# Carry and h moved to ScalarE, sums of g moved behind the second evacuation, low parts divided anew

## The edit

In the steady loop: the carry (the last column of each scan) is copied by ScalarE ahead of `to_h` and no longer by VectorE behind the scan. VectorE makes `sum1` and `sum2` behind evacuation 1 and `sum4` behind the first half of norm 1. ScalarE does `to_h(c+1, 3)` ahead of norm 3 and `norm2(b)` ahead of `to_h(c+2, 0)`. In the start-up: the low parts of Wb's quarters 2 and 3, of x's blocks 2 and 3 and of the first chunk's pieces go from GpSimd to VectorE; the Wc quarters are loaded in another order; rhs is quantized through one output tile `rb` and five input tiles with `csr` used four times; its steps are spread further into the first two chunks; the first two integer matmuls go from ahead of piece 0 to ahead of piece 3 of chunk 1.

```diff
+        rb = sbt("rb", [128, D], BF16)
-        RS = [csr[:], Z[2], Z[3], Tb, Aq, csr[:], Z[2], Z[3]]
-        SC = [gb[:], ST[1], ST[2], ST[3]]
+        RS = [csr[:], Tb, Aq, Z[2], Z[3], csr[:], csr[:], csr[:]]
+        SC = [gb[:], ST[1], ST[3], ST[2]]
...
# TensorE
                 for c in range(NCH - 1):
                     mm1(c + 1, 3)
                     if c == 1:
-                        mm3(0, 0)
-                        mm3(0, 1)
+                        scale_row()
                     for r in range(5):
+                        if c == 1 and r == 3:
+                            mm3(0, 0)
+                            mm3(0, 1)
                         prod(c, r)
...
# VectorE, scan
-                        e.wait_ge(g_pl, 7 * c - 1 + g // 2)
-                        e.wait_ge(v_car, 4 * c - 3 + g)
+                        lo_done(e, c - 1, 6 + g // 2)
+                        e.wait_ge(a_car, 4 * c - 3 + g)
...
-                    e.wait_ge(v_scan, 2 * n + 2)
-                    e.tensor_copy(car[:, 2 * g:2 * g + 2].unsqueeze(2),
-                                  G[:, 2 * g:2 * g + 2, CT - 1:CT]).then_inc(v_car, 1)
...
# VectorE, new in the start-up
+                def x_lo(m):
+
+                    e.wait_ge(a_xh, m + 1)
+                    e.tensor_tensor(xl[:, (m - 2) * 1024:(m - 1) * 1024], XT[m % 2][:],
+                                    xh[:, (m - 2) * 1024:(m - 1) * 1024], OP.subtract).then_inc(v_xl, 1)
+
+                def g_lo(r):
+
+                    e.wait_ge(a_ph, r + 1)
+                    e.tensor_tensor(piece(al, r), PSRC[r], piece(ah, r), OP.subtract).then_inc(v_pl, 1)
...
+                w_lo(2)
...
                 scan(0)
+                wc_sums(0)
+                w_lo(3)
                 scan(1)
-                wc_sums(0)
+                wc_sums(1)
+                x_lo(2)
+                x_lo(3)
                 scan(2)
...
# VectorE, steady loop
                 for c in range(1, NCH - 1):
                     a, b = 2 * c, 2 * c + 1
                     scan(4 * c + 7)
+                    evac(c, 0)
+                    if c == 1:
+                        rhs_clip(7)
+                    evac(c, 1)
+                    sum1(c + 1)
+                    sum2(c + 1)
+                    evac(c, 2)
                     if c == 1:
                         mm3_evac(0)
-                    evac(c, 0)
-                    sum1(c + 1)
-                    sum2(c + 1)
-                    evac(c, 1)
-                    evac(c, 2)
                     evac(c, 3)
-                    sum4(c + 1)
                     evac(c, 4)
                     norm1_t(a)
+                    sum4(c + 1)
                     norm1_r(a)
                     mm3_evac(a - 1)
                     evac(c, 5)
...
# ScalarE, to_h
-                    e.wait_ge(v_car, 4 * c + g + 1)
+                    e.wait_ge(v_scan, 8 * c + 2 * g + 2)
+                    e.copy(car[:, 2 * g:2 * g + 2].unsqueeze(2), G[:, 2 * g:2 * g + 2, CT - 1:CT]).then_inc(a_car, 1)
+                    e.wait_ge(a_car, 4 * c + g + 1)
...
# ScalarE, steady loop
                     a, b = 2 * c, 2 * c + 1
+                    to_h(c + 1, 3)
                     if c > 1:
                         norm3(a - 2)
-                    to_h(c + 1, 3)
...
-                    g_hi(c + 1, 0)
-                    g_hi(c + 1, 1)
+                    for r in range(4):
+                        g_hi(c + 1, r)
+                    norm1(a)
                     if c == 1:
                         norm3(0)
-                    g_hi(c + 1, 2)
-                    g_hi(c + 1, 3)
-                    norm1(a)
                     g_hi(c + 1, 4)
                     norm2(a)
                     g_hi(c + 1, 5)
...
                     norm1(b)
                     norm3(a - 1)
+                    norm2(b)
                     if c + 2 < NCH:
                         to_h(c + 2, 0)
-                    norm2(b)
+                    scale_q(b)
                     if c + 2 < NCH:
                         to_h(c + 2, 1)
-                    scale_q(b)
-                    if c + 2 < NCH:
                         to_h(c + 2, 2)
```

More of the change, by code:

```diff
@@ L148, in build_nc @@
         st_y = sems("st_y0 st_y1 st_y2 st_y3")
-        g_iota, v_id, v_set, a_lam, v_om, a_wh, v_wl, g_wl = sems("g_iota v_id v_set a_lam v_om a_wh v_wl g_wl")
+        g_iota, v_id, v_set, a_lam, v_om, a_wh, v_wl = sems("g_iota v_id v_set a_lam v_om a_wh v_wl")
         v_T, a_ch, v_cl = sems("v_T a_ch v_cl")
@@ L155, in build_nc @@
         ld_rT = sems("ld_rT0 ld_rT1")
-        a_xh, g_xl, p_m1, v_scan, v_car, a_h, v_S, a_ph, g_pl = sems(
-            "a_xh g_xl p_m1 v_scan v_car a_h v_S a_ph g_pl")
+        a_xh, g_xl, v_xl, p_m1, v_scan, a_car, a_h, v_S, a_ph, g_pl, v_pl = sems(
+            "a_xh g_xl v_xl p_m1 v_scan a_car a_h v_S a_ph g_pl v_pl")
         g_xc, g_xb, p_m2, v_z, v_s1, v_t, a_s1, v_r1 = sems("g_xc g_xb p_m2 v_z v_s1 v_t a_s1 v_r1")
@@ L171, in stq, with xl_done, lo_done @@
             return ST[n].rearrange("p (k f) -> p k f", k=NDT)[:, k0:k1, :]
+        def xl_done(e, m):
+            if m in (2, 3):
+                e.wait_ge(v_xl, m - 1)
+            else:
+                e.wait_ge(g_xl, m + 1 if m < 2 else m - 1)
+        def lo_done(e, c, n):
+            if c == 0:
+                e.wait_ge(v_pl, n)
+            else:
+                e.wait_ge(g_pl, 7 * (c - 1) + n)
         with nc.Block() as blk:
@@ L178, in load_xT @@
                         e.wait_ge(a_xh, m - 1)
-                        e.wait_ge(g_xl, m - 1)
+                        xl_done(e, m - 2)
                     e.dma_start(XT[m % 2][:], xTd.ap()[m]).then_inc(ld_xT[m % 2], 16)
@@ L184, in load_x @@
                         e.wait_ge(a_xh, i + 1)
-                        e.wait_ge(g_xl, i + 1)
+                        xl_done(e, i)
                     elif i >= 2:
@@ L193, in load_wc @@
                 def load_wc(n):
[L195 to L198, removed]
+                    if n:
+                        e.wait_ge(v_wl, (0, 2, 4, 3)[n])
                     e.dma_start(SC[n], wcTd.ap()[n]).then_inc(ld_wc[n], 16)
@@ L210, in load_r @@
                     elif j >= 5:
-                        e.wait_ge(a_rq, j - 4)
+                        e.wait_ge(a_rq, (1, 6, 7)[j - 5])
                     e.dma_start(RS[j], bass.AP(rhsTd, j * 128 * D, [[D, 128], [1, D]])).then_inc(ld_r[j], 16)
@@ L221, in turn_r @@
                     e.dma_start_transpose(qrs[:].rearrange("p (k f) -> p k f", k=NDT)[:, :, j * 128:(j + 1) * 128],
-                                          qT[j % 2][:]).then_inc(ld_rT[j % 2], 16)
+                                          rb[:]).then_inc(ld_rT[j % 2], 16)
                 def turn_q(i):
@@ L227, in turn_q @@
                         e.wait_ge(p_m3, 2 * (i - 2) + 2)
-                    else:
-                        e.wait_ge(ld_rT[i], 64)
                     e.wait_ge(v_q, i + 1)
@@ L244, in _ @@
                     e.dma_start(ST[n], wbTd.ap()[n]).then_inc(ld_wb[n], 16)
+                load_wc(0)
                 load_xT(2)
                 load_xT(3)
-                load_wc(0)
                 load_wc(1)
+                load_wc(3)
+                load_wc(2)
+                e.dma_start(bcr[:], bass.AP(bcd, 0, [[0, 128], [1, D]])).then_inc(ld_bc, 16)
                 load_x(0)
-                load_wc(2)
-                load_wc(3)
-                e.dma_start(bcr[:], bass.AP(bcd, 0, [[0, 128], [1, D]])).then_inc(ld_bc, 16)
                 load_r(0)
@@ L259, in _ @@
                 e.dma_start(gam, bass.AP(gad, 0, [[0, 128], [1, D]])).then_inc(ld_g, 16)
[L260 to L266, removed]
+                for j in range(1, 5):
+                    load_r(j)
+                turn_r(0)
+                load_r(5)
+                turn_r(1)
+                turn_r(2)
                 turn_r(3)
+                load_x(2)
+                load_xT(6)
                 turn_r(4)
-                for c in range(NCH - 1):
+                load_xT(7)
+                turn_q(0)
+                turn_r(5)
+                load_r(6)
+                load_x(3)
+                turn_r(6)
+                load_r(7)
+                turn_q(1)
+                turn_r(7)
+                for c in range(1, NCH - 1):
                     if c > 1:
@@ L272, in _ @@
                     load_x(2 * c + 2)
-                    if c == 0:
-                        turn_r(5)
                     if c + 3 < NCH:
@@ L278, in _ @@
                         store_y(0)
-                    if c == 0:
-                        turn_r(6)
                     if c + 3 < NCH:
                         load_xT(2 * c + 7)
-                    if c == 0:
-                        turn_r(7)
                     turn_q(2 * c)
-                    if c:
-                        store_y(2 * c - 1)
+                    store_y(2 * c - 1)
                     load_x(2 * c + 3)
@@ L312, in x_lo @@
```

(123 more changed lines are left out.)

## The computation

```python
lam = sigmoid(log_lambda_raw)
x_b = einsum('btd,ed->bte', x, Wb) + bb
h[t] = lam * h[t-1] + (1 - lam) * x_b[t]            # linear recurrence over t
z = layernorm(einsum('btd,ed->bte', h, Wc) + bc + x) * gamma + beta
x = layernorm(x + z)
ls = max(|x|, axis=2) / 127 ; rs = max(|rhs|, axis=0) / 127
acc = round(x / ls) @ round(rhs / rs)               # integer values within +-127
y = layernorm(x + acc * ls * rs)
```

## Baseline

| | us |
|---|---|
| median of 3 runs | 1796.77 (1793.48 to 1858.98) |
| the profiled execution | 1807.24 (span of its slowest core, 6: 1805.4) |
| busy on core 6: TensorE | 1618.9 (90%) |
| VectorE | 1295.2 (72%) |
| ScalarE | 938.9 (52%) |
| GpSimd | 786.6 (44%) |
| granted TensorE clock, cores 0 to 5 | 0.935 to 0.938 of full speed |
| cores 6 and 7 | 0.904 and 0.903 |

### Its profile

How to read it: one execution, slowest core, us unless ns; L and a number is a source line. 1 busy time by engine, 2 the same in 40 slices (tenths; PEclk the granted TensorE clock), 3 DMA queues, 4 the chain that set the end, 5 groups by cost and what they waited for, 6 DMA issues and landing times.

```text
span 1805.4 us, 30994 instructions; the slowest of 8 cores (1788.7 to 1805.4 us)
## 1 busy us (share of the span) xinstructions
PE 1618.9 (90%) x9864; PEld 1006.8 (56%) x9864; DVE 1295.2 (72%) x2060; ACT 938.9 (52%) x1666; POOL 786.6 (44%) x424
## 2 busy tenths in 40 slices
PE   7569998988888998999998888898999999999864
PEld 6345556655555665556665555665556665556621
DVE  6996667777667777666777767777766777866755
ACT  5375555555455455555455554545545545545535
POOL 4543444544443554443454444355434355434430
PEclk9799999999999998888999999997888997888987
DMA  9262122221212222112222121222221222221212
GB/s 284 89 128 60 50 80 71 77 82 59 76 48 83 71 76 81 55 48 82 71 77 82 54 72 59 82 70 78 68 67 48 82 71 77 71 64 48 69 32 64
DMA packets 107007, 135.69 MB, mean 75 GB/s; under 512 B 79712, under 2 KB 79712, under 8 KB 105952
## 3 DMA queue, kind: packets, MB, share of 16 engines
q1 hardware_dynamic: 106560, 133.72, 25.0%
q10 hardware_dynamic: 288, 0.01, 0.0%
HBM read 81.27 MB, written 33.55 MB: 64 GB/s over the span
## 4 chain that ended last, share of the span: by engine, by line
PE 33%; DVE 28%; ACT 17%; issue 17%; POOL 2%; DVEq 1%; DMA 1%; ACTq 1%; SPq 0%; POOLq 0%
PE psa L399 14%; PE psb L431 14%; DVE gS L549 6%; DVE pool L616 5%; PE psc L452 5%; DVE pool L646 3%; DVE stats L624 3%; ACT junk L875 3%; DVE pool L642 3%; ACT gS L835 2%; DVE pool L592 2%; ACT ah L851 2%; POOL al L320 2%; ACT pool L885 2%; ACT pool L896 1%
## 5 line engine op out<-in xcount | busy, mean ns | idle before, releaser
L320 POOL TENSOR_TENSOR al<-gS,ah 128x512 bf16<-128x512 f32 x160 | 220.3, 1377 | 827.9 <-ACT ah L851 827.8
L431 PE MATMUL psb<-wsh,ah 128*128 128x512 bf16 x896 | 259.5, 417 | 119.7 <-DVE pool L589 113.7
L835 ACT ACTIVATE gS<-gS,small 128x256 f32<-128x256 f32 x256 | 139.2, 591 | 329.2 <-DVE car L557 329.2
L399 PE MATMUL psa<-xh,wbh 128*128 128x256 bf16 x1984 | 253.0, 284 | 20.4 <-DVE gS L549 20.4
L431 PE MATMUL psb<-wsl,ah 128*128 128x512 bf16 x896 | 259.2, 416 | 5.7 <-DVE wsl L518 5.7
L452 PE MATMUL psc<-qrs,qT 128*128 128x512 bf16 x1008 | 243.7, 398 | 10.3 <-DMA qT<-qb 6.1
L399 PE MATMUL psa<-xh,wbl 128*128 128x256 bf16 x1984 | 250.6, 282 | 0.0
L399 PE MATMUL psa<-xl,wbh 128*128 128x256 bf16 x1984 | 250.0, 282 | 0.0
L431 PE MATMUL psb<-wsh,al 128*128 128x512 bf16 x896 | 249.9, 405 | 0.0
L399 PEld LDWEIGHTS psa<-xh,wbh 128*128 128x128 bf16 x1984 | 201.7, 102 | 64.7 <-issue 26.5
L431 PEld LDWEIGHTS psb<-wsh,ah 128*128 128x128 bf16 x896 | 90.9, 104 | 243.4 <-issue 185.0
(11 more groups left out here) (111 smaller groups left out, 2038.6 us busy)
## 6 DMA issues: line engine op xcount, KB each, us to landing
XT<-xT SPq DMA_DIRECT2D x64, 512.0 KB, 5.2
y<-pool SPq DMA_DIRECT2D x64, 512.0 KB, 3.0
pool<-x SPq DMA_DIRECT2D x62, 512.0 KB, 4.6
pool<-wbT SPq DMA_DIRECT2D x3, 1024.0 KB, 15.5
pool<-wcT SPq DMA_DIRECT2D x3, 1024.0 KB, 10.6
pool<-rhsT SPq DMA_DIRECT2D x6, 512.0 KB, 4.8
pool<-wbT SPq DMA_DIRECT2D x2, 512.0 KB, 8.5
gb<-wcT SPq DMA_DIRECT2D x1, 1024.0 KB, 12.4
```

Of the source, the lines that this page charges most:

```text
L320: e.tensor_tensor(piece(al, r), PSRC[r], piece(ah, r), OP.subtract).then_inc(g_pl, 1)
L399: ins = e.matmul(ps1[b][:, jo * CT:(jo + 1) * CT], wt[:, kk * D + j * 128: kk * D + (j + 1) * 128], xt[:, kk * CT:(kk + 1) * CT], start=(i ...
L431: ins = e.matmul(bank[:], gt[:, r * 512 + kk * 128:r * 512 + (kk + 1) * 128], wcomb(wt, WP[r], kk), start=(idx == 0 and r in (0, 1, 2, 6)) ...
L835: e.activation(gS[:, j * CT:(j + 1) * CT], gS[:, j * CT:(j + 1) * CT], AF.Identity, bias=obb[:, j:j + 1], scale=omc[:, j:j + 1]).then_inc( ...
```

## Timing with the edit

Faster: a run takes 7.3% less time than it did.

| | before | changed |
|---|---|---|
| median, us | 1796.60 | 1665.18 |
| ratio, 95% interval | | 0.9271, 0.9250 to 0.9292 |
| span of the slowest core in the profiled execution, us | 1805.4 (core 6) | 1662.4 (core 3) |
| granted clock, lowest and highest core | 0.903, 0.938 | 0.974, 0.979 |
| busy: TensorE, VectorE, ScalarE, GpSimd | 90, 72, 52, 44% | 91, 83, 58, 48% |

The kernel is 131 us faster. One execution of four took 1734.21 us, with 0.907 to 0.921 granted on cores 4 to 7; the ratio leaves it out, and likewise one of 1858.98 us before. The h was ScalarE's work before, too: of h only the place in ScalarE's order has changed.

What follows compares the result with a forecast made beforehand. The prediction took TensorE's own work to bound the chunk once VectorE's chain fell below it. From 1797 us it took 80 us of waits and added 5 us for the start-up: about 1720 us, range 1645 to 1800.

Steps and rivals of the forecast that it cites:

- 80 us of TensorE's waits: Steady part, core 6: TensorE's 17 waits of 4.7 us for VectorE's evacuations would go, taking 80 us off.
- 5 us for a fuller start-up: Start-up: VectorE takes on low parts where it is already busy, charged at 5 us.
- VectorE's chain set the chunk: Steady chunk: VectorE's chain falls by more than TensorE's 4.7 us wait, below TensorE's own work, which then bounds the chunk.
- the earlier norm 2: ScalarE, steady loop: second norm ahead of the h waiting for a scan, removing VectorE's wait of 4.8 us a chunk.
- the sums as the first part: VectorE, steady loop: second evacuation no longer waits behind sums needing h, which started piece 4 1.70 us late.
- the last sum would fall into VectorE's wait for the first norm: VectorE, steady loop: the last sum, waiting 2.03 us for GpSimd, no longer holds the evacuation after it.
- core 6's low clock: Steady part: core 6, granted 0.81 in stretches without TensorE waits, gains only in 17 chunks, 80 us.
- The other figure of the prediction: Whole kernel: 1675 us if no core is held at 0.81; a core with waits in all 27 chunks gains 127 us.
- The prediction's strongest way to a slower kernel: Steady part: busy TensorE spreads 0.81 clock to every chunk of some core, 57 us each, about 1860 us; slower 0.11.

## Review

### Why the prediction was right in direction and short in size

The forecast was 1720 us, within 1645 to 1800: 1797 us, less 80 us of TensorE's waits, plus 5 us for a fuller start-up. Measured were 1665 us.

**The main cause.** The time came from ScalarE's order. Norm 2 of the second tile and the scaling for its quantization now go ahead of the h of the next chunk's first two groups. With this move alone, in the kernel before, the time fell from 1796 to 1648 us; with it undone in the changed kernel the time rose from 1665 to 1824 us. Norm 2 and the scaling were not run apart. The kernel before, core 0, shows what stood in the way (timeline: start us, us, engine, line, idle before):

```profile
930.36 0.08 DVE L616 DVE_READ_ACCUMULATOR pool<-pool,stats 128x1 f32 x1
...
932.57 1.37 DVE L549 TENSOR_TENSOR_SCAN gS<-small,car,psa 128x256 f32<-128x256 f32 x2
934.05 0.17 DVE L557 COPY car<-gS 128x2 f32<-128x2 f32 x1
934.31 1.09 ACT L835 ACTIVATE gS<-gS,small 128x256 f32<-128x256 f32 x2 [4.11 <-DVE car L557]
935.31 1.04 ACT L880 ACTIVATE junk<-pool 128x1024 bf16<-128x1024 f32 x1
...
939.00 1.22 DVE L624 TENSOR_REDUCE stats<-pool 128x1 f32<-128x1024 f32 x1 [4.79 <-ACT pool L885]
...
942.70 1.09 ACT L835 ACTIVATE gS<-gS,small 128x256 f32<-128x256 f32 x2 [3.80 <-DVE car L557]
943.70 1.23 ACT L896 ACTIVATE pool<-pool,small,stats 128x1024 f32<-128x1024 f32 x1
945.10 0.75 DVE L634 TENSOR_SCALAR qb<-pool,small 128x1024 bf16<-128x1024 f32 x1 [2.49 <-ACT pool L896]
```

Norm 2's input is ready at 930.44, and ScalarE is idle, but the next in its order is h (L835), which waits 4.11 us for a scan that VectorE makes only after it. Norm 2 (L880) starts at 935.31, and VectorE then waits 4.79 us for its result. The same happens again with the scaling (L896), behind the second h, and costs VectorE 2.49 us. The changed kernel, core 3, same places (L622 is the end of norm 2's input, L897 and L902 norm 2, L852 h, L630 the absolute maximum, L913 the scaling, L640 the rounding):

```profile
921.08 0.08 DVE L622 DVE_READ_ACCUMULATOR pool<-pool,stats 128x1 f32 x1
...
921.25 1.06 ACT L897 ACTIVATE junk<-pool 128x1024 bf16<-128x1024 f32 x1 [0.34 <-DVE pool L622]
...
925.89 1.22 DVE L630 TENSOR_REDUCE stats<-pool 128x1 f32<-128x1024 f32 x1 [1.21 <-ACT pool L902]
925.96 1.09 ACT L852 ACTIVATE gS<-gS,small 128x256 f32<-128x256 f32 x2
...
927.85 1.24 ACT L913 ACTIVATE pool<-pool,small,stats 128x1024 f32<-128x1024 f32 x1 [0.79 <-DVE stats L634]
...
929.26 1.83 DVE L640 TENSOR_SCALAR qb<-pool,small 128x1024 bf16<-128x1024 f32 x1
```

Norm 2 starts 0.09 us after its input, and from that input to the absolute maximum it is 4.7 us instead of 8.6; the rounding (L640) has no wait, though it took 1.83 us here against 0.75, for a reason that was not followed. By these two timelines, some 3.8 + 2.5 = 6.3 us of waits a chunk leave VectorE's chain, more than the 4.9 us that TensorE was idle in a chunk. TensorE's wait for the first evacuation goes: 0.5 us each time and no longer 4.7. The Trainium skill (Perfetto Trace Analysis, Tensor Engine Instruction) says that ScalarE, VectorE and GpSimd take their instructions strictly in order; the trace agrees: 4.11 us of idle ScalarE with a ready norm behind the waiting h.

**Right: VectorE's chain set the chunk, and the earlier norm 2 was one of the ways to shorten it.** The prediction read TensorE's wait as caused by a late VectorE, listed VectorE's 4.8 us wait for norm 2, and said that its chain would fall below TensorE's work. TensorE's busy share of a chunk went from 91% to 96%.

**Wrong: the sums as the first part.** The prediction built most of its argument on the sums of g between two evacuations, because in one chunk of core 6 piece 4 visibly waited 1.70 us behind the second evacuation, and a later evacuation stood until 914.65 behind the last sum. It said that the last sum would fall into VectorE's wait for the first norm. The waits of core 0 in the kernel before, 270 to 1700 us, answer both (L616 is the second half of norm 1 on VectorE):

```profile
PE psb L431 <- DVE pool L589: 129.6, 27, 5.6
...
DVE pool L616 <- ACT stats L871: 7.8, 26, 0.3
...
PE psb L431 <- ACT ah L851: 0.9, 3, 0.3
```

The 27 waits of 4.8 us all stand ahead of piece 3, behind the first evacuation, which goes ahead of the sums in VectorE's order as it is. The waits ahead of piece 4, which the profile puts down to L851, are 0.9 us in 27 chunks (4.4 us in six waits on core 6, 1.70 the longest), so the chunk that was read was not a typical one. And VectorE's wait for the first norm is 0.3 us a chunk, where the last sum takes 2.53. The new order of the sums alone gave 18 us (1778), 12% of what norm 2 and the scaling gave alone: TensorE still waited 4.4 us a chunk, and VectorE waited 2.0 us for TensorE at the evacuation that had been freed. With norm 2 moved the sums are worth more: put back in the changed kernel they cost 29 us (1694), and the last sum then waits 5.5 us a chunk for GpSimd's low part. The prediction did not price the parts one by one against the wait that was to go.

**Wrong: the moved norm 3 was not priced.** The change also lets the h of the next chunk's last group go ahead of norm 3, and the prediction put that at nothing. It costs 57 us: with norm 3 alone put back, the changed kernel took 1607.9 us. In the changed kernel, core 3, the timeline of ScalarE and GpSimd shows it (L847 is the carry copy, L852 h, L917 norm 3, L868 the first high part, L329 GpSimd's low part, L324 the low part of x, L652 in the second fence the step of VectorE that norm 3 needs):

```profile
888.75 0.19 ACT L847 COPY car<-gS 128x2 f32<-128x2 f32 x1 [3.75 <-DVE gS L548]
889.03 1.09 ACT L852 ACTIVATE gS<-gS,small 128x256 f32<-128x256 f32 x2
890.03 1.04 ACT L917 ACTIVATE junk<-pool 128x1024 bf16<-128x1024 f32 x1
...
895.41 0.61 ACT L868 CAST ah<-gS 128x512 bf16<-128x512 f32 x1
...
896.17 1.16 POOL L329 TENSOR_TENSOR al<-gS,ah 128x512 bf16<-128x512 f32 x1 [14.48 <-ACT ah L868]
...
906.25 2.12 POOL L324 TENSOR_TENSOR xl<-XT,xh 128x1024 bf16<-128x1024 f32 x1
```

and with norm 3 put back:

```profile
858.93 1.06 ACT L917 ACTIVATE junk<-pool 128x1024 bf16<-128x1024 f32 x1 [1.34 <-DVE pool L652]
...
862.45 0.18 ACT L847 COPY car<-gS 128x2 f32<-128x2 f32 x1
862.71 1.09 ACT L852 ACTIVATE gS<-gS,small 128x256 f32<-128x256 f32 x2
...
865.59 0.61 ACT L868 CAST ah<-gS 128x512 bf16<-128x512 f32 x1
```

In the changed kernel ScalarE waits 3.75 us for the scan and does norm 3 after h, so the first high part comes 6.4 us after h begins. With norm 3 ahead it fills that wait, and the high part comes 2.9 us after. GpSimd's first low part waits for that high part, and the low part of x comes after it in GpSimd's order: it ends at 908.37, and the `mm1` matmuls that wait for it start at 908.52. TensorE's new wait of 1.5 us a chunk (38.3 us) is there in the one and gone in the other. That is the same fault as the one that the change repairs for norm 2, made in another place. Of the 57 us the wait for the low part of x is 38 us; the rest was not followed further. The parts now add up: norm 2 and the scaling gave 148 us, the sums, the carry and the start-up together 40 more (1648 to 1608), and norm 3's place took 57 back, which leaves 131. Without that unpriced loss the time would have been below the forecast's range; that it lies inside is in part luck.

**Wrong: core 6's low clock kept in the sum.** The 80 us are 17 waits of 4.7 us on core 6, which was granted 0.81 in part of its chunks and had no waits in those. But in eighteen later executions of the kernel before, at 1795 to 1797 us, every core had a mean of 0.928 or more, so core 6 as profiled did not stand for the 1797 us that the sum starts from; cores 0 to 3 and 5 had 27 waits each, some 130 us. In the profiled execution of the changed kernel no core was held, all had 0.974 to 0.979. The other figure of the prediction, about 1675 us with no core held (27 x 4.7 = 127 us of waits), was the nearer one. That it came so near is luck: it took away 4.7 us of waits a chunk, but TensorE's idle time fell by only 2.9 us, and the other 1.9 us came from the clock, which had been at 0.95 with the waits in and was at 1.00 without them.

**The price for the start-up** was 5 us. The matmuls done by 270 us rose from 1365 (core 0 before) to 1396 (core 3 after), so no loss shows there. The start-up was not run alone.

### What to carry to other kernels

Where an engine idles with ready work behind a waiting instruction in its own order, the order is the first thing to price: take, for each step that an engine waits for, the time from its input being ready to its start. Here two swaps of neighbours on an engine with 52% busy time gave 148 us, and one swap the other way cost 57 us. Before one chunk of a timeline is taken for all, sum its gaps over the other chunks in the list of waits: the gap of 1.70 us that the argument built on came to 0.9 us in all 27 chunks of another core. A change of many parts can hold a loss inside a gain; run each part alone and each part undone, since they need not agree.

### What the runs showed of the hardware

In the profiled execution the clock did not fall when TensorE got busier. With TensorE busy 96% of the steady stretch the windows of core 3 show 1.00 of full speed (2.4 GHz) from 270 to 1570 us, where the kernel before, with 4.9 us of idle time in each chunk, had 0.95 on core 0; there, stretches with gaps were at times below 1.00, for instance a mean of 0.87 in the 18 us from 832, of which TensorE was busy 12.9 (columns: us, TensorE's busy us and matmuls, granted clock, DMA share, GB/s):

```profile
832.00:850.00 18.00, 12.87 (x66) 0.87 0.15 44
...
868.00:886.00 18.00, 18.00 (x151) 1.00 0.25 74
```

The prediction's strongest way to a slower kernel, a busier TensorE held at 0.81 in every chunk, did not come about. The Trainium skill (TensorE: Matmul & The Clock Gate, Seeing it yourself) says that three or more cores of a die with dense matmuls are held at 13/16 of the clock while the load lasts. By that rule all eight cores of the changed kernel would be there; the measured 0.974 to 0.979 of the whole span, and the 1.00 of its steady part, differ from it, while core 6's 0.81 in the kernel before is that figure, though of its die only cores 6 and 7 had a low mean (0.904 and 0.903; cores 4 and 5 had 0.935 and 0.938).
